# Four heads instead of two per lot in row block 0 of a causal attention kernel

## The chip, the cores and the metric

The kernel runs on one core of a Trainium2 chip. Its engines run side by side, each through its own list of instructions in order, and meet only at semaphores: TensorE (PE in the profile; PEld is its weight load), VectorE (DVE), ScalarE (ACT), GpSimd (POOL) and SyncE (SP, which issues most DMAs). The metric is the time of one execution on the device in microseconds; the median of three runs of the kernel before is 728.53 us (727.65 to 729.74).

## The reference

A residual stack over x, two batches of 512 rows of 128 numbers. First a mixture of experts, then three attention layers with 16 heads of 64, one key and one value head for all, a null key and value in front, a causal mask and a bias per head. The core of one layer:

```python
q = (xn @ Wq).reshape(b, n, H, DH).transpose(0, 2, 1, 3)    # layers 2, 3: q and k are normalized
k, v = (kv[..., :DH], kv[..., DH:])                         # kv = xn @ Wkv, with a null row in front
sim = jnp.einsum('bhid,bjd->bhij', q, k) + bias
sim = jnp.where(causal_mask, neg, sim)
attn = jax.nn.softmax(sim, axis=-1)
out = jnp.einsum('bhij,bjd->bhid', attn, v)
x = x + layernorm(out.transpose(0, 2, 1, 3).reshape(b, n, H * DH) @ Wo, g_out)
```

## The kernel before

Each attention layer is cut into eight steps: four row blocks of 128 rows, two batches in turn. As the mask is causal, row block 0 (steps 0 and 1) needs 128 columns of scores, block 1 (steps 2 and 3) 256, blocks 2 and 3 384 and 512. A step handles its 16 heads in lots. LOTS (L118) says where a lot begins and how many heads it has: two where two fit into one PSUM bank of 512 columns, so in steps 0 to 3, and one in steps 4 to 7. In steps 0 and 1 a lot of two heads fills half of a bank.

A lot goes through five hands:

- PE, scores (L1245): two matmuls per head (q_stack, q_ones) into one of two score banks. The semaphore scores_ready is raised once, by the last matmul of the lot.
- DVE, logits (L912): per head, bias added and row minimum taken, bank to probs; then neg_max.
- ACT, exponentials (L621): per head, probs in place, with the row sum.
- PE, probs_transposed (L1261): one 128x128 transpose per head and column block into one of two banks; it waits for the lot's exponentials and for the copy of the lot before last. It is issued once the lot lies T_LAG = 3 heads back, by due (L143).
- ACT, or DVE for each fourth lot (on_vector, L154), copy_probs: the bank to probs_t in one copy. Then PE, times_values (L1271), once per four heads, AV_LAG = 5 heads back: four heads' probabilities times values.

Between the lots stands the rest of the layer, for the next step and for the one before: input_t (transpose of the normalized input), kvn and q (projections; ACT's raw_queries copies and squares them to q_raw and q_n, DVE sums the squares, POOL takes the powers and writes q_split), k_split and keys_t, r_wide (transposes of the spread reciprocals r_b), DVE's normalize (o_t), null_weights_t (null_wt), project_output (w_o), output_stats (y_sb), and queries_t (transposes of q_split, that ACT casts to q_ones and q_stack for the next step; L1228, L602). For each engine a table says at which head of the step each stands: TENSOR_AT_NARROW, SCALAR_AT_NARROW, VECTOR_AT_NARROW for steps whose lots have more than one head. For PE: input_t=0, project_kvn=2, project_q=(2, 4), r_wide=(6, 7), keys_t=8, project_output=10, queries_t=(12, 13, 14, 15). For ACT: raw_queries=(3, 5), r_wide=(6, 7), queries_t=(12, 13, 14, 15). For DVE among others normalize=(7, 8), null_weights_t=8, output_stats=12. The work of a whole lot stands at its first head. So all that has its place at a head inside a lot comes behind the whole lot. One loop per engine writes this order (step, at L657, L1027 and L1359).

Of the kernel before, what the change touches and what calls it, by code (L numbers as in the profile page):

```python
# [39 lines left out]
SEQ = 512  # L40
DIM = 128
ROWS = SEQ // P
STEPS = ROWS * BATCH
LAYERS = 3
HEADS = 16
DH = 64
INNER = HEADS * DH
GROUP = 4
# [63 lines left out]
def width(step):  # L112

    return P * (step % STEPS // BATCH + 1)

LOTS = [(s * HEADS + h, n) for s in range(STEPS) for n in [2 if 2 * width(s) <= SEQ else 1]  # L118
        for h in range(0, HEADS, n)]


def lot(i):

    first, n = LOTS[i % len(LOTS)]
    return first + i // len(LOTS) * UNITS, n, width(first // HEADS)


def last_unit(i):
    first, n, _ = lot(i)
    return first + n - 1  # L130


def lots_of(s):

    return [i for i in range((s // STEPS + 1) * len(LOTS)) if lot(i)[0] // HEADS == s]

# [12 lines left out]
def left(lag):  # L149

    return [j for j in range(len(LOTS)) if last_unit(j) > UNITS - 1 - lag]


def on_vector(i):  # L154

    return i % 4 == 3


def copied_by(vector, i):

    return sum(on_vector(j) == vector for j in range(i + 1))


def group_of(i):

    return last_unit(i) // GROUP
# [9 lines left out]
def build(nc, d, out):  # L176
    with ExitStack() as ctx:
        def sb(name, shape, dt=F32):
            return ctx.enter_context(nc.sbuf_tensor(name, shape, dt))
# [60 lines left out]
        probs_t = sb("probs_t", [P, T_RING, SEQ])  # L240
# [102 lines left out]
        def wait_copied(eng, layer, i):  # L343

            v = on_vector(i)
            eng.wait_ge(copied_vector if v else copied_scalar,
                        layer * copied_by(v, len(LOTS) - 1) + copied_by(v, i))

        def wait_times_values(eng, layer, i):

            if layer * len(LOTS) + i >= 0:
                eng.wait_ge(av_ready, layer * (STEPS * GROUPS) + group_of(i) + 1)
# [740 lines left out]
        def _(pe):  # L1093
            def mm(to, stationary, moving, start=True, stop=True):
                return pe.matmul(to, stationary, moving, start=start, stop=stop, skip_group_check=True)  # L1095
# [175 lines left out]
            def times_values(layer, i):  # L1271

                first, n, w = lot(i)
                first = first // GROUP * GROUP
                s, g = first // HEADS, first % HEADS // GROUP
                step, lots = Step(layer, s), range(i + 1 - GROUP // n, i + 1)
                for v in (False, True):
                    copied = [j for j in lots if on_vector(j) == v]
                    if copied:
                        wait_copied(pe, layer, copied[-1])  # L1280
                if layer * STEPS + s >= 1:
                    pe.wait_ge(o_ready, step.count(HALVES, g // 2 - 1))
                slot = lots[0] % T_RING
                for c in range(w // P):
                    for side in range(2):
                        if n == 1:
                            moving = probs_t[:, slot + side:slot + GROUP:2, P * c:P * (c + 1)]
                        else:
                            moving = probs_t[:, slot:slot + 2, w * side + P * c:w * side + P * (c + 1)]
                        to = av_bank[g // 2][DH * side:DH * (side + 1), 2 * P * (g % 2):2 * P * (g % 2 + 1)]  # L1290
                        ins = mm(to, values[:, s % BATCH, c, :], moving, start=(c == 0),
                                 stop=(c == w // P - 1))
                ins.then_inc(av_ready, 1)
# [110 lines left out]
            for i in left(AV_LAG):  # L1404
                if last_unit(i) % GROUP == GROUP - 1:
                    times_values(LAYERS - 1, i)
# [56 lines left out]
```

## Time and profile before

| | |
|---|---|
| median of 3 runs | 728.53 us |
| profiled execution | 729.32 us, span 727.5 us |
| PE busy | 641.5 us (88%) |
| DVE busy | 544.3 us (75%) |
| ACT busy | 508.4 us (70%) |
| POOL busy | 312.6 us (43%) |
| mean granted TensorE clock | 0.970 |
| chain that ended last | PE 50%, ACT 20%, DVE 15%, issue 13% |

Busy shares are means over the whole span. The chain goes from the last instruction back to what released it, and so on; its shares say on which engine the time lay that nothing else hid. A timeline row has the start, the duration, engine, line, operation, what it writes and reads, the count, and in brackets how long the engine stood idle ahead of it and what ended that. Matmuls are pipelined, so rows of PE overlap.

### The profile page before, as it was taken

How to read it: one execution, taken by the hardware profiler on the slowest of the kernel's cores; microseconds unless marked ns; L12 is line 12 of the kernel's file. 1: busy time of each engine (PE TensorE's matmuls, PEld its weight loads, DVE VectorE, ACT ScalarE, POOL GpSimd, SP SyncE). 2: the span in 40 equal slices, each digit the busy share in tenths (PEclk: the TensorE clock that was granted, in tenths of full speed). 3: DMA queues.
4: the chain of work that ended last, by engine and by line, in shares of the span. 5: the costliest groups of instructions: out<-in, count | busy, mean ns of one | idle time of the engine just before them, and what ended most of it. 6: DMA issues, size and time to landing. Idle time of an engine off the chain costs nothing.

```text
span 727.5 us, 13930 instructions
## 1 busy us (share of the span) xinstructions
PE 641.5 (88%) x4196; PEld 475.5 (65%) x4196; DVE 544.3 (75%) x1852; ACT 508.4 (70%) x1415; POOL 312.6 (43%) x326
## 2 busy tenths in 40 slices
PE   5886898788998999887889999999878889999996
PEld 5452775566766777665766676767656666767774
DVE  2869358979878778678877877867787887787764
ACT  1512566787687787776678678788578777868863
POOL 2476056635634515435653451532553465154100
PEclk9989689999999999999999999999999999999999
DMA  8700300998992400600000000000000000000000
GB/s 209 188 1 0 117 1 0 233 121 175 201 126 69 180 2 0 232 2 1 1 1 1 1 1 2 1 1 1 1 2 4 5 1 5 6 0 5 5 2 7
DMA packets 26903, 34.81 MB, mean 48 GB/s; under 512 B 4800, under 2 KB 15424, under 8 KB 26832
## 3 DMA queue, kind: packets, MB, share of 16 engines
q1 hardware_dynamic: 21552, 25.01, 10.8%
q10 hardware_dynamic: 5280, 8.93, 9.6%
q8 instruction: 35, 0.57, 0.3%
q14 instruction: 36, 0.29, 0.1%
HBM read 25.03 MB, written 8.91 MB: 47 GB/s over the span
## 4 chain that ended last, share of the span: by engine, by line
PE 50%; ACT 20%; DVE 15%; issue 13%; DMA 1%; POOL 0%; ACTq 0%; DVEq 0%; SPq 0%; POOLq 0%
PE bank L1095 41%; PE bank L1267 7%; ACT probs L627 6%; ACT q_ones L609 4%; ACT q_stack L610 4%; DVE probs L929 3%; ACT probs_t L641 2%; DVE o_t L966 1%; ACT q_n L600 1%; PE bank L1307 1%; DVE k_split L887 1%; ACT o_t L618 1%; DVE values L880 1%; DMA x_res<-in_x 1%; DVE sumsq L872 1%
## 5 line engine op out<-in xcount | busy, mean ns | idle before, releaser
L929 DVE CUSTOM_DVE_ANT_0 probs<-bank,bias,neg_null 128x128 f32<-128x128 f32 (+3 forms) x384 | 203.1, 548 | 101.4 <-PE bank L1095 96.2
L627 ACT ACTIVATE probs<-probs,neg_max 128x128 f32<-128x128 f32 (+3 forms) x384 | 216.6, 570 | 63.0 <-DVE neg_max L929 61.6
L641 ACT COPY probs_t<-bank 128x512 f32<-128x512 f32 (+2 forms) x216 | 111.7, 519 | 69.4 <-PE bank L1267 69.0
L1095 PE MATMUL bank<-keys,q_stack 128*128 128x128 f32 (+3 forms) x384 | 156.9, 420 | 0.0
L1267 PE MATMUL bank<-ident,probs 128*128 128x128 f32 x960 | 153.9, 275 | 2.9 <-ACT probs_t L641 2.6
L1095 PE MATMUL bank<-probs_t,values 128*64 128x256 f32 x960 | 125.9, 391 | 12.4 <-DVE o_t L966 10.0
L1267 PEld LDWEIGHTS bank<-ident,probs 128*128 128x128 f32 x960 | 116.7, 141 | 21.5 <-issue 4.5
L1095 PE MATMUL bank<-keys,q_ones 128*128 128x128 f32 (+3 forms) x384 | 121.0, 326 | 0.0
L492 POOL COPY r_b<-r_denom 128x512 f32<-128x512 f32 x48 | 29.4, 612 | 193.2 <-DVE null_w L958 193.2
L472 POOL TENSOR_TENSOR r_norm<-sumsq,norm_power 128x9 f32<-128x9 f32 (+1 forms) x48 | 82.9, 1727 | 62.0 <-DVE sumsq L873 61.1
L1095 PEld LDWEIGHTS bank<-probs_t,values 128*64 128x64 f32 x960 | 61.4, 137 | 50.0 <-issue 20.9
L1095 PEld LDWEIGHTS bank<-keys,q_stack 128*128 128x128 f32 x384 | 75.4, 196 | 27.7 <-issue 24.0
L1095 PEld LDWEIGHTS bank<-keys,q_ones 128*128 128x128 f32 x384 | 75.0, 195 | 11.7 <-issue 11.7
L627 ACT ACTIVATION_READ_ACCUMULATOR probs<-probs,neg_max 128x1 f32 x384 | 76.9, 200 | 0.0
L1095 PE MATMUL bank<-ident_r,q_split 128*128 128x128 f32 x384 | 60.0, 284 | 13.7 <-ACT q_stack L610 11.2
L609 ACT CAST q_ones<-bank 64x512 fp32r<-64x512 f32 x96 | 55.9, 582 | 14.5 <-PE bank L1095 14.2
L1095 PEld LDWEIGHTS bank<-ident_r,q_split 128*128 128x128 f32 x384 | 50.2, 194 | 23.9 <-issue 23.7
L484 POOL TENSOR_TENSOR q_split<-q_n,q_split 128x512 fp32r<-128x512 f32 x48 | 61.2, 1275 | 4.0
L1095 PE MATMUL bank<-w_o,o_t 128*128 128x128 f32 x384 | 52.2, 293 | 7.1 <-DVE null_wt L970 7.1
L463 POOL TENSOR_TENSOR y_rstd<-y_var,rsqrt_power 128x1 f32<-128x1 f32 x24 | 13.4, 560 | 102.5 <-DVE y_var L978 102.5
L610 ACT CAST q_stack<-bank 128x512 fp32r<-128x512 f32 x96 | 56.6, 590 | 0.0
L1095 PEld LDWEIGHTS bank<-w_o,o_t 128*128 128x128 f32 x384 | 48.5, 205 | 11.4 <-DVE o_t L966 6.3
(146 smaller groups left out, 963.2 us busy)
## 6 DMA issues: line engine op xcount, KB each, us to landing
rel_bias<-m_bias ACTq DMA_DIRECT2D x2, 4096.0 KB, 46.5
bias<-rel_bias SPq DMA_DIRECT2D x2, 4096.0 KB, 14.6
bias<-in_attn_bias SPq DMA_DIRECT2D x1, 4096.0 KB, 32.3
bias<-in_attn_bias SPq DMA_DIRECT2D x1, 3072.0 KB, 27.9
bias<-in_attn_bias SPq DMA_DIRECT2D x1, 2048.0 KB, 9.6
w_q<-in_w_q SPq DMA_DIRECT2D x1, 1536.0 KB, 7.4
bias<-in_attn_bias SPq DMA_DIRECT2D x1, 1024.0 KB, 10.0
x_res<-in_x SPq DMA_DIRECT2D x2, 256.0 KB, 5.3
```

Of the source, the lines that this page charges most:

```text
L463: pool.tensor_tensor(y_rstd[:], y_var[:], rsqrt_power[:, 0:1], ALU.pow).then_inc(y_rstd_ready, 1)
L472: pool.tensor_tensor(r_norm[:, a:b], sumsq[:, a:b], power, ALU.pow).then_inc(norm_ready, 1)
L484: pool.tensor_tensor(q_split[:, h0:h1, 1, :], q_n[:, h0:h1, :], q_split[:, h0:h1, 0, :].bitcast(F32), ALU.subtract).then_inc(q_low, 1)
L492: pool.tensor_copy(r_b[:, hs, :], r_denom[:, hs].unsqueeze(2).to_broadcast([P, HALF, DH])).then_inc(r_spread, 1)
L600: act.activation(squares, misc[half][:], ACT.Square).then_inc(q_sq_sb, 1)
L609: act.copy(q_ones[0:DH, b, hs, :].rearrange("p h c -> p (h c)"), misc[g % 2][0:DH, :])
L610: act.copy(q_stack[:, b, hs, :].rearrange("p h c -> p (h c)"), misc[g % 2][:]).then_inc(q_ready, 1)
L627: act.activation(probs[:, i % RING, cols], probs[:, i % RING, cols], ACT.Exp, bias=neg_max[:, s % BATCH, h:h + 1], scale=-1.0, accum_out=s ...
L641: act.copy(probs_t[:, i % T_RING, 0:n * w], probs_t_bank[i % 2][:, 0:n * w]).then_inc(copied_scalar, 1)
L929: dve.tensor_tensor_reduce(probs[:, i % RING, cols], scores_ps[i % 2][:, cols], part[:, h, :], -1.0, neg_null[:, s % BATCH, h:h + 1], ALU. ...
L1095: return pe.matmul(to, stationary, moving, start=start, stop=stop, skip_group_check=True)
L1267: ins = pe.transpose(probs_t_bank[i % 2][:, P * c:P * (c + 1)], probs[:, i % RING, P * c:P * (c + 1)], ident[:])
```

## The change

The number of heads in a lot becomes as many as fit into a bank, at most four. Steps 0 and 1 of each layer get four lots of four heads instead of eight of two; steps 2 to 7 keep theirs. A layer has 88 lots instead of 96, and since both are multiples of eight, the rings and DVE's share of the copies fall on the same lots from step 2 on. In times_values the four heads now lie side by side in one slot.

```diff
-LOTS = [(s * HEADS + h, n) for s in range(STEPS) for n in [2 if 2 * width(s) <= SEQ else 1]
+LOTS = [(s * HEADS + h, n) for s in range(STEPS) for n in [min(GROUP, SEQ // width(s))]
         for h in range(0, HEADS, n)]
...
                 for c in range(w // P):
                     for side in range(2):
-                        if n == 1:
+                        if n == GROUP:
+                            moving = probs_t[:, slot, :].rearrange("p (j i c) -> p i j c", j=2, i=2)[:, side]
+                        elif n == 1:
                             moving = probs_t[:, slot + side:slot + GROUP:2, P * c:P * (c + 1)]
```

ACT in step 1 of a layer, from the first copy of the raw queries to the spread reciprocals (o_t). Before:

```order
L599 COPY q_raw<-bank 128x512
L600 ACTIVATE q_n<-bank 128x512
L641 COPY probs_t<-bank 128x256
L627 ACTIVATE probs,sums<-probs,neg_max 128x128 x2
L599 COPY q_raw<-bank 128x512
L600 ACTIVATE q_n<-bank 128x512
L641 COPY probs_t<-bank 128x256
L627 ACTIVATE probs,sums<-probs,neg_max 128x128 x2
L618 COPY o_t<-bank 128x512 x2
```

ACT at the same place, now:

```order
L599 COPY q_raw<-bank 128x512
L600 ACTIVATE q_n<-bank 128x512
L641 COPY probs_t<-bank 128x512
L627 ACTIVATE probs,sums<-probs,neg_max 128x128 x4
L599 COPY q_raw<-bank 128x512
L600 ACTIVATE q_n<-bank 128x512
L618 COPY o_t<-bank 128x512 x2
L641 COPY probs_t<-bank 128x512
```

Between the two copies of raw queries stand the exponentials of heads 4 to 7 instead of 4 and 5; heads 6 and 7 moved ahead of the second.

DVE in step 1, from k_split (the last of the keys' work) to the keys' cast. Before:

```order
L888 TENSOR_TENSOR k_split<-k_n,k_split 128x64
L929 ISA probs,neg_max<-bank,bias,neg_null 128x128
L929 ISA neg_max 128x1
L929 ISA probs,neg_max<-bank,bias,neg_null 128x128
L929 ISA neg_max 128x1
L966 TENSOR_TENSOR o_t<-bank,o_t 128x512
L970 COPY null_wt<-bank 16x128
L929 ISA probs,neg_max<-bank,bias,neg_null 128x128
L929 ISA neg_max 128x1
L929 ISA probs,neg_max<-bank,bias,neg_null 128x128
L929 ISA neg_max 128x1
L938 COPY probs_t<-bank 128x256
```

DVE at the same place, now:

```order
L888 TENSOR_TENSOR k_split<-k_n,k_split 128x64
L929 ISA probs,neg_max<-bank,bias,neg_null 128x128
L929 ISA neg_max 128x1
L929 ISA probs,neg_max<-bank,bias,neg_null 128x128
L929 ISA neg_max 128x1
L929 ISA probs,neg_max<-bank,bias,neg_null 128x128
L929 ISA neg_max 128x1
L929 ISA probs,neg_max<-bank,bias,neg_null 128x128
L929 ISA neg_max 128x1
L966 TENSOR_TENSOR o_t<-bank,o_t 128x512
L970 COPY null_wt<-bank 16x128
L905 CAST keys<-bank 128x2x128
```

The logits of heads 10 and 11 moved ahead of normalize (o_t) and null_wt, and the copy of probs_t went to the next step.

PE at the start of layer 1, from the last scores of the first lot to kvn; L1267 are transposes of probabilities. Before:

```order
L1095 MATMUL bank<-keys,q_stack 128x128
L1095 MATMUL bank<-keys,q_ones 128x128
L1267 MATMUL bank<-ident,probs 128x128 x8
L1095 MATMUL bank<-probs_t,values 64x256 x8
L1203 MATMUL bank<-ident,xn 128x128
L1095 MATMUL bank<-keys,q_stack 128x128
L1095 MATMUL bank<-keys,q_ones 128x128
L1095 MATMUL bank<-keys,q_stack 128x128
L1095 MATMUL bank<-keys,q_ones 128x128
L1267 MATMUL bank<-ident,probs 128x128 x4
L1095 MATMUL bank<-w_kvn,xn_t 128x144
```

PE at the same place, now:

```order
L1095 MATMUL bank<-keys,q_stack 128x128
L1095 MATMUL bank<-keys,q_ones 128x128
L1267 MATMUL bank<-ident,probs 128x128 x12
L1095 MATMUL bank<-probs_t,values 64x256 x8
L1203 MATMUL bank<-ident,xn 128x128
L1095 MATMUL bank<-w_kvn,xn_t 128x144
```

The transposes of the last head of layer 0 moved ahead of the value products and of the input's transpose.

## Rows read from the trace of the kernel before

**Rows 1.** Engines by stretch: span, busy us of PE, PEld, DVE, ACT, POOL, clock.

```profile
317.60:339.50 21.90, 17.14 (x119) 12.45 (x118) 18.08 (x72) 15.78 (x57) 11.63 (x12) 1.00 0.00 1
308.00:313.00 5.00, 4.71 (x25) 4.15 (x25) 3.54 (x12) 1.37 (x8) 2.97 (x4) 0.66 0.01 3
```

**Rows 2.** Timeline of PE, step 1 of layer 1: start, us, what, idle before.

```profile
317.63 0.28 PE L1095 MATMUL bank<-keys,q_stack 128*128 128x128 f32 x1
317.74 0.28 PE L1095 MATMUL bank<-keys,q_ones 128*128 128x128 f32 x1
...
321.42 0.51 PE L1095 MATMUL bank<-w_kvn,xn_t 128*128 128x144 f32 x2 [0.37 <-ACT xn_t L589]
...
323.94 1.12 PE L1095 MATMUL bank<-w_q,xn_t 128*128 128x512 f32 x2
...
326.33 0.63 PE L1307 MATMUL bank<-ident,r_b 128*128 128x128 f32 x4 [0.19 <-ACT q_n L600]
...
331.78 2.02 PE L1095 MATMUL bank<-w_o,o_t 128*128 128x128 f32 x16 [0.29 <-DVE null_wt L970]
...
334.15 0.33 PE L1095 MATMUL bank<-keys,q_stack 128*128 128x128 f32 x1
...
336.15 1.08 PE L1095 MATMUL bank<-ident_r,q_split 128*128 128x128 f32 x8 [0.52 <-DVE y_sb L974]
...
339.47 0.33 PE L1095 MATMUL bank<-keys,q_stack 128*128 128x256 f32 x1
...
341.95 0.30 PE L1203 MATMUL bank<-ident,xn 128*128 128x128 f32 x1 [1.00 <-ACT q_stack L610]
```

**Rows 3.** Timeline of ACT, the same step.

```profile
324.05 0.42 ACT L627 ACTIVATE probs<-probs,neg_max 128x128 f32<-128x128 f32 x1
...
324.44 0.41 ACT L627 ACTIVATE probs<-probs,neg_max 128x128 f32<-128x128 f32 x1
...
325.10 0.59 ACT L599 COPY q_raw<-bank 128x512 f32<-128x512 f32 x1 [0.16 <-PE bank L1095]
...
336.82 0.58 ACT L609 CAST q_ones<-bank 64x512 fp32r<-64x512 f32 x1 [0.38 <-PE bank L1095]
```

**Rows 4.** Timeline of DVE, the same step.

```profile
328.88 1.17 DVE L887 CAST k_split<-k_n 128x128 fp32r<-128x128 f32 x1
...
330.22 0.35 DVE L929 CUSTOM_DVE_ANT_0 probs<-bank,bias,neg_null 128x128 f32<-128x128 f32 x1
...
330.76 0.69 DVE L966 TENSOR_TENSOR o_t<-bank,o_t 128x512 f32<-128x512 f32 x1
...
331.37 0.27 DVE L970 COPY null_wt<-bank 16x128 f32<-16x128 f32 x1
...
335.17 0.35 DVE L929 CUSTOM_DVE_ANT_0 probs<-bank,bias,neg_null 128x128 f32<-128x128 f32 x1
```

**Rows 5.** Timeline of POOL, the same step.

```profile
328.64 1.32 POOL L484 TENSOR_TENSOR q_split<-q_n,q_split 128x512 fp32r<-128x512 f32 x1
```

**Rows 6.** Timeline of PE, from step 7 of layer 0 into layer 1.

```profile
296.48 0.62 PE L1267 MATMUL bank<-ident,probs 128*128 128x128 f32 x4
...
297.94 0.51 PE L1095 MATMUL bank<-w_kvn,xn_t 128*128 128x144 f32 x2 [0.84 <-ACT xn_t L589]
...
299.88 1.95 PE L1095 MATMUL bank<-probs_t,values 128*64 128x256 f32 x16
...
308.68 3.49 PE L1095 MATMUL bank<-w_o,o_t 128*128 128x128 f32 x16 [0.29 <-DVE null_wt L970]
...
314.32 1.08 PE L1095 MATMUL bank<-ident_r,q_split 128*128 128x128 f32 x8 [0.20 <-DVE y_sb L974]
```

**Rows 7.** Timeline of ACT, the same place.

```profile
295.67 1.09 ACT L641 COPY probs_t<-bank 128x512 f32<-128x512 f32 x2
```

**Rows 8.** Groups of instructions by form, ACT's copies: count, busy us, mean ns.

```profile
L641 ACT COPY probs_t<-bank 128x512 f32<-128x512 f32 x108 | 63.5, 591 | 33.7 <-PE bank L1267 33.7
...
L641 ACT COPY probs_t<-bank 128x256 f32<-128x256 f32 x36 | 13.8, 384 | 19.5 <-PE bank L1267 19.4
```

## The prediction

> **What bounds the kernel now.** I read the stretches first, then each engine's timeline through one narrow step (a step is one row block of one batch, 16 heads; steps 0 and 1 of each layer, row block 0, are the narrow ones and the only ones whose work is regrouped), and last the timeline over a layer's start. In the stretch of a whole narrow step PE is busy 17.1 of 21.9 us, DVE 18.1, ACT 15.8, at a granted clock of 1.00 [rows 1]. No engine is full: the step is a chain that passes from one to the other. PE's row says by whom each stall ends: kvn waits for ACT's xn_t, the second r_b transposes for ACT's q_n, the output projection (w_o) for DVE's null_wt, the queries' transposes (q_split) for DVE's y_sb [rows 2]. So what counts is how many instructions stand, on ACT and DVE, ahead of those four. The step runs from its first score matmul at 317.63 to that of the next at 339.47: 21.84 us [rows 2].
>
> **What the change removes.** In six narrow steps the ACT copies of 128x256 fall from 36 to 18 copies of 128x512: 36 x 0.384 less 18 x 0.591 is 3.2 us of ACT time [rows 8], and DVE's from 12 to 6. The same transposes, scores, exponentials and value products remain. None of the four stalls waits for one of these copies, so the 3.2 us are worth little by themselves; I count nothing, and bound it by 0 and 3.2 us.
>
> **What it moves.** An operation that stood "at head 2" or "at head 5" stood behind two or four or six heads and now stands behind four or eight. Unit prices: score matmuls start every 0.11 us [rows 2], two per head; an exponential 0.39 us per head (324.05 to 324.44) [rows 3]; logits on DVE 0.27 per head (330.22 to 330.76 for two) [rows 4]. From the start of a narrow step:
>
> 1. Up to kvn nothing changes. Four heads instead of two delay the scores by 4 x 0.11 = 0.44 us, and four exponentials stand ahead of xn_t instead of two; but ACT now comes to them earlier, as no copy and no two exponentials interrupt the casts of the queries any more. First score + 1.30 + 0.39 + 4 x 0.39 gives the same moment as before: kvn at 321.42.
> 2. Then the scores of heads 4 to 7 and four transposes instead of two precede the second query projection: 323.94 + 0.44 + 0.2 = 324.6. Four exponentials, not two, stand ahead of q_raw on ACT. They run from about 324.6 to 326.2, so q_raw goes from 325.10 [rows 3] to 326.2: +1.1 us. The r_b transposes and the scores of the third group wait for that: +1.1.
> 3. DVE: the sum of the first squares stands behind the logits of this group, whose scores are ready 0.44 later and which take 2 x 0.27 longer: the chain on POOL starts 1.0 later. k_split is held until POOL's q_split is done: its cast took 1.17 us and POOL's last one ends at 328.64 + 1.32 = 329.96, 0.09 ahead of it [rows 4, 5]. So the third group's logits begin at 330.22 + 1.0. Behind them stand normalize and null_wt, after four logits instead of two: +0.54. w_o starts at 331.78 + 1.55 = 333.3.
> 4. From w_o to the next scores it is 334.15 - 331.78 = 2.37 us [rows 2]: 335.7. Before, the logits at 335.17 came when DVE was through with its small work, not when the scores were ready. Now the scores of four heads are ready at 335.7 + 1.3 = 337.0, four logits take 1.1 and stand ahead of y_sb; from there to q_split it is 336.15 - 335.17 - 0.54 = 0.44 [rows 2, 4]. q_split at 338.55 instead of 336.15: **+2.4 us**.
> 5. From q_split to the next step's first score: 339.47 - 336.15 = 3.32 us, paced by ACT's casts, which begin 0.67 after q_split [rows 2, 3]. Unchanged: the four exponentials are done at 337.0 + 0.4 + 1.6 = 339.0, the casts can begin at 339.2. Two scores and their transposes, which filled the gap between the casts' transposes, now stand ahead of them; that is in step 4.
>
> Three steps 1: 3 x 2.4 = 7.2 us. Bounds for one: 1.1 (only the delay of q_raw survives) and 3.2 (the 0.8 of the third stage repeats at y_sb).
>
> **The start of layers 1 and 2.** The first score group is followed by the transposes of the last three heads of width 512, in one piece. The third of them needs the PSUM bank that ACT's copy of the first frees, and ACT comes to it after its casts, at 295.67 [rows 7]; 0.59 [rows 8] and a hand-over of 0.14 later it is 296.4. Before, PE passed that place with two transposes, then the value products and the input transpose, and did the third at 296.48 [rows 6], nearly the same moment. Now the value products (16 matmuls, 1.9 us as at 299.88 [rows 6]) and the input transpose stand behind it: input transpose at 298.8, xn_t 0.45 later and kvn 0.43 after that, 299.7 against 297.94: +1.8 us. Behind kvn the list goes on as in a step 1: 0.44 + 0.54 more until POOL's chain and k_split (2.8), 0.54 more for the four logits ahead of null_wt (3.35): w_o at 308.68 + 3.4 = 312.1. In the trace w_o ran here 3.49 us against 2.02 [rows 2, 6], with a granted clock of 0.66 over the stretch [rows 1], that is partly at the lower level (1.2 GHz). At the full clock the four terms of point 4 give 312.1 + 2.37 + 1.3 + 1.1 + 0.44 = 317.3 for q_split, against 314.32 [rows 6]: **+3.0 us**; with w_o again at the lower clock +4.5. Two such steps: 6.0 us. Bounds for one: 1.8 and 4.6.
>
> **The first step of the first layer.** Nothing precedes it, there is no output projection, and the 24 null-output matmuls that lie in the middle hide ACT's delay of the second projection. Left are two more exponentials ahead of the casts (2 x 0.39): I take +0.7, bounds 0 and the 2.4 of a step 1.
>
> **What comes back.** Step 2 (width 256) begins behind a narrow one. Before, input_t waited 1.00 us until 341.95, for the casts of the queries [rows 2], between which a copy (0.38 [rows 8]) and two exponentials (0.78) stood, 1.2 us together. They are gone: input_t some 1.0 sooner, kvn up to 1.2. DVE, with a full copy among its first work, lets through somewhat less: -0.9 each, bounds 0 and -1.2; 3 x -0.9 = -2.7 us.
>
> **The clock.** With ten more idle microseconds on PE I expect about one more stretch at the lower level that falls on w_o: +1.5 us (3.49 - 2.02) [rows 2, 6], bounds 0 and 4.5.
>
> **The sum.** 7.2 + 6.0 + 0.7 - 2.7 + 1.5 = +12.7 us. The profiled execution took 729.32 us, 1.8 outside its span of 727.5: 742.0. The median of the runs shown is 0.8 lower: **741.2 us**.
>
> A rule of the Trainium skill bears on step 3: SBUF — State Buffer, section "SBUF: two separate sides", says that VectorE and GpSimd take a shared port pair as an exclusive lock, and that whoever comes second waits the whole instruction of the other. The trace agrees: the k_split cast of 1.17 us ends 0.09 us after POOL's instruction. By that rule the two stay in step and the third group's logits move by POOL's 1.0 us, as in the sum. Were the long cast only an accident of that place, it would come back short, by an estimate 0.9 us shorter: +1.5 for a step 1, and 2.7 us less in the sum, which is inside the range.
>
> **The rivals.**
> - *The fuller bank wins: faster.* Mechanism: ACT, rid of half its copies and with its casts in one piece, frees the input transpose earlier in each step that follows a narrow one, and the chain follows it. For it: the two stalls of 1 us at 341.95 and the 3.2 us of copies. Against it: the q_raw of the same step stands behind two more exponentials. It decides if q_raw is not later than the 325.10 of before plus the gain. Price: 6 x -1.0, with no loss in between: 729.3 - 6 - 0.8 = 722.5 us.
> - *No change.* The 21.9 - 17.1 = 4.8 us that PE idles in a narrow step [rows 1] take up the delays. Against it: those idle times are just the waits that get longer. 728.5.
> - *Only the first delay passes.* +1.1 for each step 1, +1.8 at two layer starts, -2.7 back, and 0 to 1.5 for the clock: 3.3 + 3.6 - 2.7 = +4.2, less the 0.8 between profile and median: 733 to 735.
> - *More than summed.* The stalls that get longer keep PE at the lower clock: at both w_o of the layers' starts and in one step 1, with the upper bounds of the steps: 3 x 3.2 + 2 x 4.5 + 0.7 - 2.7 + 1.5 = +18: 746.6. TensorE: Matmul & The Clock Gate, section "HAM oscillation — how this bites in real kernels", says that idle gaps bring the clock down and so favours this one. The trace has such a fall at 308 [rows 1], behind stalls of 1 us and less.
>
> **How the numbers follow.** Forecast 0.60 (737 to 745 by itself), more than summed 0.15, only the first delay 0.14, faster 0.06, no change 0.05. The range 733 to 748 leaves out the last two and the far end of the "more" case. By about 0.3% (2.2 us, the runs of before lie 2.1 apart) this kernel can be told from no change: faster 0.06, same 0.05, slower 0.89.
>
> **What would show it.** A narrow step 1 of 24.2 us between first scores, with kvn 3.8 us after the first; q_raw's second copy 8.6 us after it (7.5 before); w_o 15.7 after it (14.15); q_split 20.9 after it (18.5). At the start of layers 1 and 2 one stall of nearly 2 us ahead of the third transpose, and kvn 1.8 us later behind the first score than before. An input transpose without its 1.0 us wait in step 2. The prediction is wrong if narrow steps stay at 21.8, or if steps 3 to 7 of a layer, whose lots are as before, change their length.

## Result and the profile after

The changed kernel takes 763.08 us (median of 4 runs, 761.86 to 766.32) against 729.13 us before (median of 4, 727.65 to 730.72): 1.047 times the time before, interval 1.043 to 1.052. That is slower, as forecast, but by 34 us where 12.7 were forecast, outside the stated range of 733 to 748 us.

First the page of the changed kernel: busy times, the granted clock in 40 slices, and three of its groups.

```profile
span 760.1 us, 13831 instructions
PE 661.9 (87%) x4196; PEld 489.2 (64%) x4196; DVE 541.6 (71%) x1846; ACT 508.2 (67%) x1397; POOL 312.6 (41%) x326
PEclk9988788999998999978999999999869999999999
PE 53%; ACT 20%; DVE 13%; issue 12%; DMA 1%; POOL 0%; DVEq 0%; ACTq 0%; SPq 0%; POOLq 0%
L641 ACT COPY probs_t<-bank 128x512 f32<-128x512 f32 (+1 forms) x198 | 108.5, 550 | 92.4 <-PE bank L1267 92.1
L1095 PE MATMUL bank<-ident_r,q_split 128*128 128x128 f32 x384 | 59.5, 283 | 20.8 <-ACT q_stack L610 18.0
L1095 PE MATMUL bank<-w_o,o_t 128*128 128x128 f32 x384 | 53.9, 298 | 15.4 <-DVE null_wt L970 13.9
```

ACT's copies went from 111.7 to 108.5 us, the 3.2 us that the prediction counted. PE has as many matmuls as before (4196) and is busy 20.4 us longer (641.5 before): the same work ran slower. PE's idle time grew by 12.2 us (98.2 against 86.0), near the ten that the prediction expected. The clock's row says where the work ran slower: it stands below 9 in ten of the 40 slices, against three before: in five from before the loop to the end of layer 0's narrow steps, in two at the narrow steps of layer 1 and in two at those of layer 2, and in one in the middle of layer 0. The mean granted clock of the profiled execution is 0.94, before 0.97.

The same step as in [rows 1, 2], step 1 of layer 1, PE's timeline after. Its first score matmul stands at 334.37, that of the next step at 361.49: 27.1 us instead of 21.84.

```profile
334.37 0.27 PE L1095 MATMUL bank<-keys,q_stack 128*128 128x128 f32 x1
...
338.73 0.85 PE L1095 MATMUL bank<-w_kvn,xn_t 128*128 128x144 f32 x2 [0.46 <-ACT xn_t L589]
...
344.74 2.08 PE L1095 MATMUL bank<-w_q,xn_t 128*128 128x512 f32 x2
...
348.08 0.77 PE L1309 MATMUL bank<-ident,r_b 128*128 128x128 f32 x4 [0.41 <-ACT q_n L600]
...
352.86 2.02 PE L1095 MATMUL bank<-w_o,o_t 128*128 128x128 f32 x16 [1.52 <-DVE null_wt L970]
...
357.90 1.08 PE L1095 MATMUL bank<-ident_r,q_split 128*128 128x128 f32 x8 [0.52 <-DVE y_sb L974]
...
360.06 0.64 PE L1095 MATMUL bank<-ident_r,q_split 128*128 128x128 f32 x4 [1.08 <-ACT q_stack L610]
...
361.49 0.33 PE L1095 MATMUL bank<-keys,q_stack 128*128 128x256 f32 x1
```

The waits are those that the prediction named, in its order, and one more: the transposes of q_split now wait 1.08 us for ACT's casts (q_stack), in the gap that two scores and their transposes filled before. But kvn took 0.85 us where it took 0.51 [rows 2], and the second projection (w_q) 2.08 where it took 1.12. The stretches of the changed kernel, with the same columns as [rows 1], show the reason:

```profile
304.92:334.37 29.45, 22.29 (x151) 16.65 (x150) 17.64 (x72) 18.53 (x61) 11.59 (x12) 0.94 0.42 144
334.37:361.49 27.12, 22.80 (x118) 15.92 (x118) 16.48 (x70) 15.75 (x53) 11.58 (x12) 0.75 0.00 1
322.00:324.00 2.00, 0.44 (x2) 0.30 (x2) 2.00 (x12) 1.57 (x9) 1.92 (x2) 1.00 0.02 4
324.00:326.00 2.00, 1.85 (x10) 1.88 (x11) 1.93 (x4) 0.18 (x2) 1.83 (x3) 0.62 0.03 8
332.00:334.00 2.00, 0.73 (x5) 0.66 (x6) 1.51 (x7) 2.00 (x5) 1.14 (x3) 1.00 0.01 4
336.00:348.00 12.00, 11.21 (x35) 6.18 (x33) 5.05 (x26) 6.46 (x24) 3.45 (x3) 0.50 0.00 0
```

At 322 to 324 PE is busy 0.44 of 2.00 us, as it waits for null_wt; behind it the clock falls. At 332 to 334 it is busy 0.73 of 2.00, waiting for ACT's casts (q_stack); behind it the clock stands at the lower of its two levels (1.2 instead of 2.4 GHz, granted 0.50) for 12 whole microseconds, in which PE is busy 11.21. The stalls are those of the forecast. What becomes of the clock behind them is not. Nor does each such stall bring it down: the wait of 1.52 us for null_wt at 352.86 above is followed by a w_o of 2.02 us, at the whole clock. Which of several stalls decides, the traces do not show.

### The profile page after: what moved, and what is told of

The parts are those of the page before. It is cut to its first block, busy times and chain, and to the rows that moved or that the text cites. A ratio compares the mean times of both kernels' runs of the same rounds, so it can differ in the third digit from the quotient of the medians.

```text
span 760.1 us, 13831 instructions
## 1 busy us (share of the span) xinstructions
PE 661.9 (87%) x4196; PEld 489.2 (64%) x4196; DVE 541.6 (71%) x1846; ACT 508.2 (67%) x1397; POOL 312.6 (41%) x326
## 4 chain that ended last, share of the span: by engine, by line
PE 53%; ACT 20%; DVE 13%; issue 12%; DMA 1%; POOL 0%; DVEq 0%; ACTq 0%; SPq 0%; POOLq 0%
PE bank L1095 44%; PE bank L1267 8%; ACT probs L627 6%; ACT q_ones L609 4%; ACT q_stack L610 3%; DVE probs L929 2%; ACT probs_t L641 2%; ACT q_n L600 1%; DVE o_t L966 1%; PE bank L1309 1%; DVE k_split L887 1%; ACT o_t L618 1%; DVE values L880 1%; DMA x_res<-in_x 1%; DVE sumsq L872 1%
## 5 line engine op out<-in xcount | busy, mean ns | idle before, releaser
L641 ACT COPY probs_t<-bank 128x512 f32<-128x512 f32 (+1 forms) x198 | 108.5, 550 | 92.4 <-PE bank L1267 92.1
L1267 PE MATMUL bank<-ident,probs 128*128 128x128 f32 x960 | 152.5, 279 | 6.7 <-ACT probs_t L641 6.1
L1095 PE MATMUL bank<-probs_t,values 128*64 128x256 f32 x960 | 130.4, 402 | 7.2 <-DVE o_t L966 7.0
L1267 PEld LDWEIGHTS bank<-ident,probs 128*128 128x128 f32 x960 | 119.5, 143 | 26.0 <-issue 8.3
L1095 PE MATMUL bank<-keys,q_ones 128*128 128x128 f32 (+3 forms) x384 | 123.8, 335 | 0.0
L1095 PEld LDWEIGHTS bank<-keys,q_stack 128*128 128x128 f32 x384 | 78.0, 203 | 26.5 <-issue 22.8
L1095 PEld LDWEIGHTS bank<-keys,q_ones 128*128 128x128 f32 x384 | 78.1, 203 | 10.7 <-issue 10.7
L1095 PE MATMUL bank<-w_o,o_t 128*128 128x128 f32 x384 | 53.9, 298 | 15.4 <-DVE null_wt L970 13.9
L609 ACT CAST q_ones<-bank 64x512 fp32r<-64x512 f32 x96 | 55.9, 582 | 13.3 <-PE bank L1095 12.8
L1095 PEld LDWEIGHTS bank<-w_o,o_t 128*128 128x128 f32 x384 | 49.5, 208 | 19.6 <-DVE o_t L966 12.6
L463 POOL TENSOR_TENSOR y_rstd<-y_var,rsqrt_power 128x1 f32<-128x1 f32 x24 | 13.4, 560 | 112.8 <-DVE y_var L978 112.8
## 6 DMA issues: line engine op xcount, KB each, us to landing
bias<-in_attn_bias SPq DMA_DIRECT2D x1, 3072.0 KB, 17.3
```

The costliest lines, as they stand in the source:

```text
L463: pool.tensor_tensor(y_rstd[:], y_var[:], rsqrt_power[:, 0:1], ALU.pow).then_inc(y_rstd_ready, 1)
L609: act.copy(q_ones[0:DH, b, hs, :].rearrange("p h c -> p (h c)"), misc[g % 2][0:DH, :])
L641: act.copy(probs_t[:, i % T_RING, 0:n * w], probs_t_bank[i % 2][:, 0:n * w]).then_inc(copied_scalar, 1)
L1267: ins = pe.transpose(probs_t_bank[i % 2][:, P * c:P * (c + 1)], probs[:, i % RING, P * c:P * (c + 1)], ident[:])
```

## Where the time is lost, by place

kvn is projected once a step, so its start is a mark in every step. How much later it stands than in the kernel before, in the profiled executions (us; "with filler" is the run fill_after, below):

| kvn in | L0 s0 | s1 | s2 | s3 | s5 | s6 | L1 s0 | s1 | s2 | s3 | s7 | L2 s0 | s1 | s2 | s3 | s6 |
|---|---|---|---|---|---|---|---|---|---|---|---|---|---|---|---|---|
| after | 2.7 | 3.8 | 8.4 | 8.5 | 8.5 | 12.3 | 14.0 | 17.3 | 21.7 | 20.7 | 21.0 | 24.3 | 27.9 | 32.4 | 32.6 | 32.6 |
| with filler | 2.0 | 2.2 | 6.9 | 8.0 | 8.1 | 8.1 | 9.8 | 10.9 | 12.3 | 11.2 | 11.7 | 13.4 | 14.4 | 15.8 | 15.6 | 15.6 |

Nearly everything is lost by step 3 of each layer, in the narrow steps and the one behind them. The one large exception is 3.8 us between steps 5 and 6 of layer 0, where the clock was low from about 232 to 240, though nothing was regrouped there. Layers 1 and 2 lost 8.7 and 11.6 us, where the forecast has 4.5 each.

## The experiments

Theories at this point. *Order*: the small work behind four heads, with the prices of the prediction, some 11 us. *Clock*: the longer stalls bring PE to its lower level, and that is the rest. *Hand-over*: the full bank, which all must await in one piece, costs by itself. Each run was timed against the kernel before on the same chip. Its clock lets a run be laid beside the others: time at the lower level is 2 x (1 - mean clock) x span, 44 us in the profiled execution before and 91 in that after.

### Order by itself, and filler

**pairs** keeps the two-head lots, banks and copies of the kernel before and issues them in twos:

```
-                for i, k, h in heads_of(s):
-                    if k == lot(i)[0]:
+                for first_of, k, h in heads_of(s):
+                    for i in starts(first_of, k):   # width 128: lots i and i+1 at heads 0, 4, 8, 12
```

> The kernel before with its two-head lots, banks and copies, but in narrow steps (width 128) two lots are issued one after the other at heads 0, 4, 8 and 12, so that the small work stands behind four heads as in the changed kernel. Order theory: it is the regrouping of the small work that costs, whatever the size of a copy: 758 to 768 us, like the changed kernel (763), with kvn of step 1 of layer 1 some 17 us late against before. Rival, the full bank itself (one copy of 512 columns that all four transposes and value products must await) costs: then it stays at 729 to 735. If both count, between.

Measured: 774.11 us, 1.061 times before (1.058 to 1.064), mean clock 0.926 in the profiled execution. That is above the 758 to 768 expected: the regrouping by itself does all of the harm, and more. The hand-over theory, which wanted 729 to 735, falls: a full bank is 11 us better than two half ones with the small work in the same order. What makes pairs the dearer, its extra copies or that four heads there take both score banks and in the changed kernel one, is not shown.

**fill_after** and **fill_before** put matmuls of the identity ahead of PE's waits in narrow steps, into the next score bank:

```
+            def filler(layer, i, count):
+                if count == 0:
+                    return
+                if i >= 1:
+                    wait_units(pe, logits_ready, layer, i - 1)
+                for _ in range(count):
+                    mm(scores_ps[(i + 1) % 2][:, 0:P], ident_r[:], ident_r[:])
...
+                            filler(layer, i, count.get("project_output", 0))   # after: 10
                             project_output(before)
```

> The changed kernel with 128-column matmuls of the identity put ahead of PE's long waits in narrow steps, about 50 a step, into the next score bank, which is overwritten; nothing else is moved. Clock theory: of the 34 us lost some 18 to 20 are PE at its lower level (about 71 us of low-clock stretches against 27 before); with PE kept active they fall below 30 us and the time to 742 to 750. Order theory alone: the waits' enders are on ACT and DVE and do not change, 761 to 768, the filler costing up to 5 us where it outlasts a wait.

> The kernel before with the same kind of filler ahead of its own waits in narrow steps (about 34 matmuls a step). Clock theory: its 27 us of low-clock stretches shrink, worth up to half of what falls on a busy PE: 720 to 727. Order theory: no change or slower by the filler that outlasts a wait, 729 to 733.

Measured: 748.51 us (742.72 to 752.68; 1.025 times before, 1.019 to 1.031) and 726.32 us (725.19 to 728.47; 0.996 times before, 0.994 to 0.998), both where the clock theory wanted them (742 to 750, 720 to 727). In the changed kernel nearly half of the surplus (15 of 34 us) is gone, with nothing in the order changed and some 230 matmuls more. Of its page the busy times and the clock, and then its stretches over the two steps of layer 1 that are shown above for the changed kernel:

```profile
PE 664.4 (89%) x4424; PEld 501.3 (67%) x4424; DVE 545.8 (73%) x1846; ACT 508.2 (68%) x1397; POOL 313.3 (42%) x326
PEclk9988898999999999999999999999999999999998
```

```profile
300.70:328.57 27.87, 26.15 (x200) 20.91 (x200) 17.64 (x72) 18.55 (x61) 11.60 (x12) 1.00 0.42 152
328.57:352.78 24.21, 20.98 (x154) 16.72 (x154) 17.60 (x70) 15.54 (x53) 11.65 (x12) 1.00 0.00 1
```

Its step 1 at the whole clock is the step that the prediction drew, and it is read against it mark by mark further down:

```profile
328.57 0.28 PE L1095 MATMUL bank<-keys,q_stack 128*128 128x128 f32 x1
...
332.32 0.51 PE L1095 MATMUL bank<-w_kvn,xn_t 128*128 128x144 f32 x2 [1.11 <-ACT xn_t L589]
...
342.46 1.28 PE L1095 MATMUL bank<-ident_r 128*128 128x128 f32 x10
...
344.15 2.02 PE L1095 MATMUL bank<-w_o,o_t 128*128 128x128 f32 x16 [0.41 <-DVE null_wt L970]
...
349.19 1.08 PE L1095 MATMUL bank<-ident_r,q_split 128*128 128x128 f32 x8
...
352.78 0.34 PE L1095 MATMUL bank<-keys,q_stack 128*128 128x256 f32 x1
```

The row at 342.46 is filler. It takes up all but 0.41 of the wait for null_wt, and w_o runs in 2.02 us.

**fill_after_half** has half the filler; **fill_before_less** has it at five waits alone.

> The changed kernel with half the filler at the same places. It gives the dose: if the filler's use is the clock and its cost is small, this stands between 763 and 748.5, at a mean clock between 0.937 and 0.972, on one line with the others (0.39 us of time for each us at the lower clock). If the filler's own time were a large part of the 748.5, the half dose would be as good or better at no higher clock: 742 to 748.

> The kernel before with filler at its five longest waits of a narrow step alone, half as many matmuls. If the full filler (726.3) costs some 5 us of its own, as the line of 0.39 us says, and this still keeps the clock at 0.98: 721 to 725, faster than both kernels. If the clock falls back to 0.97: 727 to 731. Rival (filler has no cost of its own): 726 to 727.

Measured: 757.43 us (755.43 to 765.81), clock 0.951, between the two as a dose should be; and 727.30 us (725.65 to 730.57), 0.995 times before (0.993 to 0.998). The hope for 721 to 725 was not met. The mean clock is 0.979, less than the 0.985 of the full filler; that less filler also costs less of its own rests on the price worked out below, and the run alone does not tell it from a filler without a cost (726 to 727 expected).

### One delay alone

**delay_q**: the kernel before; in narrow steps ACT copies the second half of the queries one lot later.

```
+SCALAR_AT_FIRST = dict(input_t=0, raw_queries=(3, 6), r_wide=(6, 7), queries_t=(12, 13, 14, 15))
```

> The kernel before, two-head lots, with one delay: in narrow steps ACT copies the second half of the queries behind the exponentials of heads 6 and 7 (head 6 instead of 5). One cause of the changed kernel by itself. Delay at its own price: 0.8 to 1.9 us in each of six steps if all of it reaches w_o, 3 to 8 us with little clock: 733 to 738. Clock theory: a delay in PE's path starts low stretches, the mean clock falls from 0.97 and the loss is over 1.5 times the delays seen in steps at full clock: 737 to 745. Rival (hidden behind POOL's chain): 729 to 732.

Measured: 741.01 us (735.51 to 746.22), 1.014 times before (1.008 to 1.020). Six moves of one copy cost 10 us, inside the 737 to 745 of the clock theory and above the 733 to 738 of the delay alone. The trace of step 1 of layer 1 (two rows of PE's timeline, then two stretches) shows how:

```profile
328.74 0.63 PE L1308 MATMUL bank<-ident,r_b 128*128 128x128 f32 x4 [2.35 <-ACT q_n L601]
...
333.87 3.21 PE L1096 MATMUL bank<-w_o,o_t 128*128 128x128 f32 x16
```

```profile
326.00:328.00 2.00, 0.39 (x4) 0.15 (x2) 0.38 (x4) 2.00 (x8) 1.92 (x2) 1.00 0.00 0
330.00:336.00 6.00, 5.18 (x24) 4.26 (x24) 5.00 (x23) 2.23 (x10) 4.76 (x5) 0.50 0.00 0
```

The wait for q_n grew from 0.19 [rows 2] to 2.35 us. Behind it the clock is at the lower level from 330 to 336, and w_o takes 3.21 us instead of 2.02. Of the 2.2 us that the wait grew by, w_o shows 1.9: it begins 1.9 us later after the first score than before (16.0 against 14.15), part of that already at the lower level; then w_o itself takes 1.2 us more.

**q1_early** takes that same delay away from the changed kernel: TENSOR project_q=(2, 3), SCALAR raw_queries=(3, 3) in the four-head steps.

> The changed kernel, but in narrow steps the second projection of the queries is issued at head 3 and ACT's copy of it too, ahead of the second group's four exponentials: it takes away the delay of q_raw (forecast at 1.1 us a step, seen as 12.5 us after the first score in a step that ran at the lower clock). Order theory with my prices: 6 x 1.1 less, 755 to 758. Clock theory: what is worth 1.1 us in delay brings back clock too where the stall ahead of it started a low stretch: 740 to 754. Rival (the delay of q_raw is hidden behind POOL's or DVE's): 762 to 765.

Measured: 772.81 us (770.46 to 774.41), 10 us slower than the changed kernel, where both theories wanted it faster. In step 1 of layer 1 the copy does come earlier, at 346.72 with the first score at 337.72, 9.0 us after it instead of 12.5 (346.85 less 334.37). But both projections now stand ahead of the second group's scores, its logits on DVE begin 10.4 us after the first score (348.13) instead of 8.7 (343.02), and behind them come the first squares and POOL's chain. w_o begins 19.6 us after the first score instead of 18.5. DVE's small work then meets POOL's (DVE, then POOL):

```profile
352.04 1.17 DVE L885 SCALAR_TENSOR_TENSOR k_n<-kvn,r_norm,k_factor 128x64 f32<-128x64 f32 x1
353.24 0.67 DVE L890 CAST k_split<-k_n 128x128 fp32r<-128x128 f32 x1
353.94 1.31 DVE L891 TENSOR_TENSOR k_split<-k_n,k_split 128x64 fp32r<-128x64 f32 x1
...
352.08 1.04 POOL L477 TENSOR_TENSOR q_n<-q_raw,r_norm 128x512 f32<-128x512 f32 x1
353.21 0.62 POOL L484 TENSOR_SCALAR q_split<-q_n 128x512 fp32r<-128x512 f32 x1
353.91 1.26 POOL L487 TENSOR_TENSOR q_split<-q_n,q_split 128x512 fp32r<-128x512 f32 x1
```

Three instructions that take 0.27, 0.23 and 0.23 us in the changed kernel take 3.2 together, each ending within 0.1 us of POOL's instruction beside it. (In the kernel before one of the three was long too, the cast of 1.17 us [rows 4].) The Trainium skill, SBUF — State Buffer, section "SBUF: two separate sides", states the rule (a shared port pair, held for a whole instruction), and here the trace agrees in the second and third, where POOL's row starts first by 0.03 us; in the first DVE's row starts 0.04 us ahead of POOL's and is long all the same. How much of the 10 us this meeting costs was not tested. What the run does show is that this delay could not be taken away by itself: the theory that q_raw's copy leads this chain in the changed kernel fell.

### Step 0 and step 1 apart, and other places

**step0_only** and **step1_only** have four-head lots in one of the two narrow steps:

```
-LOTS = [... for n in [min(GROUP, SEQ // width(s))] ...
+LOTS = [... for n in [min(GROUP if s == 0 else 2, SEQ // width(s))] ...
```

A layer then has 92 lots, no multiple of the 8 slots of the ring of transposed probabilities, so past the seam of the layer loop some value products read another slot than the reference wants, with the same shapes and waits.

> Four-head lots in step 0 of each layer alone, two-head lots in step 1 as before. In the filled version of the changed kernel, whose clock is whole, step 0 of layer 1 took 27.9 us between first scores (25.0 before) and step 1 24.2 (21.8 before), as forecast. If the time is these delays plus clock: 3 x about 2.5 of delays and a share of the clock's loss: 738 to 747. Rival (the loss needs both steps in a row, the clock falling only after the second): 734 to 738, and more than half of the 33 us is left for the two together.

> Four-head lots in step 1 of each layer alone. Delays 3 x 2.4 less 3 x 0.9 given back, 4.5 us, plus clock: 736 to 750. If the parts add up, the surplus over the kernel before of this run and of the run with step 0 alone make 33 us together within 5; if the clock's loss is a matter of both steps, clearly less than 33.

Measured: 751.75 us, 1.026 times before (1.019 to 1.033), and 744.60 us, 1.017 (1.010 to 1.024), against 729.96 before: +21.8 and +14.6, together 36.4 for the 34 of both. With about 5 us of uncertainty in each the parts add up, so the clock does not need both steps in a row. Step 0 is dearer than expected (738 to 747), step 1 as expected (736 to 750).

**tuned4** moves three places in the four-head steps; **tune_c** the third alone; **fill_tuned4** and **fill_tune_c** are these with filler.

```
 VECTOR  query_squares 4 -> 3;  normalize (7, 8) -> (7, 7), null_weights_t 8 -> 7 (TENSOR too)
 third:  VECTOR output_stats 12 -> 11;  TENSOR and SCALAR queries_t (12, 13, 14, 15) -> (11, 11, 14, 15)
```

> The changed kernel with three places moved in the four-head steps: DVE sums the first squares ahead of the second group's logits (head 3 instead of 4); DVE's normalize and null_wt, and PE's transposition of the null weights, stand ahead of the third group's logits (7 instead of 8); y_sb and the first two transposes of the queries stand ahead of the fourth group (DVE 11 instead of 12, PE and ACT 11, 11, 14, 15). Order theory: the delay is made of these queue places, 1.0 + 1.2 + 1.6 us a step, so 6 x 2.5 to 3.8 us come back, and clock with them: 733 to 748. Rival (four heads in one lot cost through the longer hand-over, the small work only waits for it): 755 to 765.

> The same with some 35 filler matmuls a narrow step ahead of PE's waits. Clock theory: some 10 us below the run without filler, 724 to 738; if the order is mended as well as thought it comes near the kernel before with filler (726). If the moved places have themselves taken the idle time away, filler brings under 3 us.

> The changed kernel with one of the three places alone: y_sb and the first two transposes of the queries stand ahead of the fourth group's scores, logits and exponentials. Order theory: the four heads ahead of y_sb and of the casts cost 1.6 us a step, 6 x 1.6 = 10 back, 745 to 756 with what the clock gives. Rival (the gain is lost again at the next step's start, as casts then stand behind the exponentials): 759 to 764.

> The same with filler. Against the filled changed kernel (748.5, about 43 us at the lower clock) only the order differs: 738 to 744 if the 1.6 us a step are real, 747 to 750 if they are not.

Measured: tuned4 753.70 us, 1.022 times before (1.012 to 1.031), 9 us better than the changed kernel but short of the 733 to 748 expected; fill_tuned4 756.04, 1.031 (1.023 to 1.040); tune_c 760.03, 1.038 (1.033 to 1.043); fill_tune_c 742.64, 1.016 (1.012 to 1.019). The third place gave 3 us without filler, as its rival wanted (759 to 764), and 6 with filler, not 10. Up to step 3 fill_tune_c's kvn marks fall behind those of before by 3.4 us in layer 1 and 2.6 in layer 2, fill_after's by 3.1 and 3.9; one w_o of fill_tune_c took 3.65 us at the lower level, 1.6 more than the other. That is (1.0 + 1.6) / 4, about 0.6 us a step, of the 1.6 (in layer 0 it is 3.1 us for two steps). The rest may be lost again at the next step's start, as the rival of tune_c has it: the input transpose then waits for casts that stand behind the exponentials. That was not tested by itself. fill_tuned4 missed by most (724 to 738 expected). Three stretches of its trace:

```profile
534.00:536.00 2.00, 0.90 (x8) 0.46 (x4) 1.93 (x7) 0.00 (x0) 1.83 (x3) 1.00 0.00 0
536.00:538.00 2.00, 2.00 (x16) 2.00 (x17) 1.93 (x10) 1.75 (x9) 1.80 (x2) 0.90 0.05 12
538.00:558.00 20.00, 20.00 (x83) 16.23 (x82) 8.31 (x41) 9.37 (x29) 2.30 (x4) 0.50 0.00 0
```

One stretch in which PE is busy 0.90 of 2.00 us, a wait of 1.10 us for k_split in it, is followed at 538 by 20 us at the lower level in which PE is busy all the time. Some filler lies in that stretch: four of its matmuls take 1.11 us at 540.64, where four take 0.66 in fill_after (348.60). There it does not lift the clock and may only lengthen the stretch; that filler helps where it stands inside the wait, ahead of the fall, is argued from these two traces and not shown apart.

**fill_pairs**: the order of pairs with the filler of fill_after.

> The run with pairs of two-head lots (774, 117 us of it at the lower clock) with the filler of the changed kernel. If the fuller bank itself costs nothing or gives back, and the loss is order and clock, this stands a few us above the filled changed kernel (748.5): 748 to 756. If it falls clearly below 748, the one-piece hand-over does cost, and the clock had hidden that.

Measured: 764.03 us, 1.037 times before (1.029 to 1.046): 10 below pairs, 15.5 above fill_after and above the 748 to 756 expected. With filler too, the two half banks are dearer than the full one with the small work in the same order. In this order the full bank is a gain.

### What the runs say together

A kernel's own runs differ in clock, and that gives the price of the lower level with the program unchanged. delay_q ran 735.51 us at a clock of 0.967 and 746.22 at 0.948, that is 48 and 77 us at the lower level: 10.7 / 29 = 0.37. The 44 runs of the kernel before give 0.37 as well, the four of the changed kernel 0.37; other kernels scatter from 0.2 to 0.5 about it, and pairs, whose four runs lie within 1.6 us, gives no slope. That the same price holds between two kernels is an assumption. With 0.37 (means over the runs):

| kernel | mean us | us at lower level | less 0.37 x that |
|---|---|---|---|
| before | 730.5 | 45 | 714.0 |
| after | 763.6 | 97 | 727.7 |
| pairs | 774.2 | 117 | 731 |
| fill_before | 726.7 | 21 | 718.9 |
| fill_before_less | 727.7 | 31 | 716.2 |
| fill_after | 748.1 | 43 | 732.3 |
| fill_after_half | 759.0 | 80 | 729.5 |
| step0_only | 749.9 | 70 | 724.1 |
| step1_only | 745.1 | 72 | 718.5 |
| delay_q | 740.9 | 62 | 717.8 |
| q1_early | 772.6 | 104 | 734.2 |

The last column is worked out, not measured. By it the change costs 727.7 - 714.0 = 13.7 us by its order and 0.37 x 52 = 19.3 by the clock. A check that leans on 0.37 only through the filler's price: fill_after and the kernel before spend about equally long at the lower level (43 and 45 us) and differ by 17.6 us; the filler's own price is, by the same column, 4.9 in the one kernel (718.9 - 714.0) and 4.6 in the other, 2.2 and 1.8 at half the dose, so 17.6 - 4.7 = 12.9 us are order. The profile has its own version of the two parts: PE idle 12.2 us longer and busy 20.4 us longer. With 0.3 or 0.5 for 0.37 the clock's part would be 16 or 26 us; the division is known no better than that.

## Why the prediction was wrong

The step that failed is the clock: taken at +1.5 us with bounds 0 and 4.5, and 19 (16 to 26) as worked out from the runs. The prediction let one more w_o fall on the lower level. In the trace whole stretches of step 1 do, 12 us of PE's work at 336 to 348, and the clock falls behind waits that the prediction itself had in its list or its point 5: null_wt, the gap between the casts, and in delay_q q_n.

The sum is also not what its words say. Its two layer starts, at +3.0 each, put w_o at the full clock where the trace before has 3.49 us, so each holds 1.5 us that the clock gives back. One more slow w_o on top leaves the clock at 1.5 - 3.0 = -1.5 us in all, one slow w_o fewer than before instead of one more. With +4.5 for each start, as the prediction gives it for the lower level, the terms of order are 14.2 us and the total 15.7. The runs make the order 12.9 to 13.7, close to those 14.2. In part that is luck, as the layers miss in opposite directions (below).

The reading of PE's waits left out the two longest of step 1, though they change no term of the sum:

```profile
328.69 0.65 PE L1095 MATMUL bank<-probs_t,values 128*64 128x256 f32 x4 [1.10 <-DVE o_t L966]
...
330.36 0.44 PE L1095 MATMUL bank<-ident_r,k_split 128*128 128x128 f32 x2 [0.81 <-DVE k_split L888]
```

The clock stayed whole behind them in the kernel before [rows 1], so the forecast could not read off the trace which stalls bring it down.

Point by point, step 1 of layer 1 after its first score, in fill_after, where the clock is whole:

| mark | before | forecast | fill_after | after |
|---|---|---|---|---|
| kvn | 3.79 | 3.8 | 3.75 | 4.36 |
| q_raw, second copy | 7.47 | 8.6 | 8.49 | 12.48 |
| w_o | 14.15 | 15.7 | 15.58 | 18.49 |
| q_split | 18.52 | 20.9 | 20.62 | 23.53 |
| next first score | 21.84 | 24.2 | 24.21 | 27.12 |

- **Points 1 to 4** held: delays of 1.0, 1.4 and 2.1 us at q_raw, w_o and q_split. POOL and k_split stay in step as in point 3 (the cast took 1.18 us in fill_after). In the changed kernel the cast came behind POOL's instruction and took 0.23; the copy of values ahead of it was the long one (0.68 us, 0.18 before).
- **Point 5** missed by 0.27: q_split to the next first score takes 3.59 us, not 3.32. The copy of the transposes and four exponentials end at 358.87, 0.97 after q_split (before 0.67); the prediction had them done before. The step of 24.21 us hits the forecast of 24.2 because this miss and q_split, 0.3 early, cancel: that is luck.
- **The start of layers 1 and 2**: the stall ahead of the third transpose was to be nearly 2 us and is 1.86 (row at 308.75 of the changed kernel, below); kvn stands 1.7 later, forecast 1.8. Step 0 of layer 1 takes 27.87 us in fill_after, from 25.0: +2.8 for the 3.0, which has w_o at the full clock as fill_after does (2.02 us). In the changed kernel w_o takes 3.45 us there and the step 29.45, +4.4, as forecast for that case (+4.5).
- **The first layer** was under-sized. The forecast has 0.7 for step 0, 2.4 for step 1 and -0.9 for step 2, together 2.2; fill_after lost 7 us between its first kvn (0.8 late) and step 3, two w_o at the lower level in it (3.41 and 2.86 us instead of 2.02), which is 2.2 of the 7. Why the rest is there stays open. Layers 1 and 2 lost 3.5 and 3.9 us in fill_after, forecast 4.5 each. Step by step, step 0 alone has 724.1 - 714.0 = 10 us of order, forecast 6.7, or 9.7 with w_o slow in both starts as before; step 1 alone 4.5, forecast 4.5 (7.2 less 2.7).
- **What comes back in step 2**: the input transpose of the changed kernel has lost its wait of 1.00, as forecast; between the first scores of steps 2 and 3 fill_after wins back 2.1 us in layer 1 (13.3 late, then 11.2; 0.6 of it is a w_o that took 2.66 us before) and 1.2 in layer 2 (16.8, then 15.6), where 0.9 were forecast. In layer 0, with a slow w_o, 0.9 more are lost.
- **What it removes**, taken at 0 with a bound of 3.2: pairs and the changed kernel differ by the lots alone, and in their order the full bank gives 3 us by the last column of the table (731 - 727.7), 11 with the clock.
- **Steps 3 to 7** kept their length but for the 3.8 us between steps 5 and 6 of layer 0. There PE waited 1.46 us in the middle of w_o, was busy 0.90 of 2.00 us, and the clock fell; the profile puts down that wait to nothing ("issue"), and why it came stays open. It is not in the trace of fill_after.

PE's timeline at the start of layer 1, after, against [rows 6]:

```profile
308.75 0.63 PE L1267 MATMUL bank<-ident,probs 128*128 128x128 f32 x4 [1.86 <-ACT probs_t L641]
...
311.97 0.51 PE L1095 MATMUL bank<-w_kvn,xn_t 128*128 128x144 f32 x2 [0.46 <-ACT xn_t L589]
...
324.15 3.45 PE L1095 MATMUL bank<-w_o,o_t 128*128 128x128 f32 x16 [1.53 <-DVE null_wt L970]
```

The rival "more than summed" named the right mechanism, with TensorE: Matmul & The Clock Gate of the Trainium skill, section "HAM oscillation — how this bites in real kernels", for it (idle gaps bring the clock down), and had a chance of 0.15 and a price of 18 us in all. But it was mis-sized in the same way: it let two or three w_o run slow and left the rest at full speed. The trace before already had the means for a wider range: 44 us at the lower level in a kernel whose narrow steps wait about a microsecond at a time. A safe bound for the clock was not one instruction, but every narrow step run at half speed behind each new wait: up to the 17 us of PE's work [rows 1] in each of six.

## A version that is faster than both

fill_before (726.32 us, 0.996, interval 0.994 to 0.998) and fill_before_less (727.30, 0.995, interval 0.993 to 0.998) compute the same as the kernel before and are 3 to 4 us, about half a per cent, faster than it: two-head lots, and idle PE time in the narrow steps filled with matmuls whose result is overwritten. fill_before is the best version here, and the gain is small.

## What to carry to other kernels

When a change makes PE wait longer in several places, price two things: the delays along the chain, and PE's own work behind each new wait at the lower clock; the second can be the larger. Look at the time at the lower level (2 x (1 - mean clock) x span) of every run before reading differences of single rows, and repeat one version with filler inside the waits: where the clock then stays whole, it shows the schedule by itself. Small work that stands "at head k" moves when the lots grow, so a larger lot needs its places set anew, and moving one of them may bring work of two engines to the same moment.

## What the hardware showed unexpectedly

- The lower level lasts although PE is busy: 20.00 of 20.00 us (fill_tuned4, 538 to 558). What ends it no run here shows.
- A microsecond at the lower level costs 0.37 us in the mean of a kernel's own runs. In step 1 of layer 1 it is less: 13.6 us at the lower level (2 x 0.25 x 27.12) make the step 2.9 us longer than in fill_after, 0.2 for each. The Trainium skill, TensorE: Matmul & The Clock Gate, section "HAM oscillation — how this bites in real kernels", works with the ratio of the clocks, 0.5 for each. The runs give less. An explanation (argued, not tested) is that part of those microseconds lies beside other engines' work.
- The clock spreads a kernel's own runs: 726.5 to 736.3 us for the kernel before in 44 runs, 735.5 to 746.2 for delay_q in four. With so wide a spread one profiled execution is one draw, and the places of its low stretches need not be the same in the next (argued: each kernel has one trace).
